# Fused linear attention and mixture of experts: choices in pieces of 4 and 12 tiles, queries divided before the product, third dense step ahead of the first routed expert, its rows in two loads

## What was changed

- **Choices in unequal pieces.** `HALVES = 2` becomes `PIECES = ((0, 1), (1, 3))`: the first piece is one group (4 tiles), the second three groups (12 tiles). GpSimd waits for both slot rows of a piece, and its gates, before the piece's first scatter. The experts' first slot is added by a matmul into the same PSUM place as the count; `slots` makes both choices at once. DVE runs `gates(1)` and `slots(1)` before `early_hidden(0, 1)` and the last two splits of `xT`; before, `gates(1)` was last.
- **The start reordered.** Group 0 goes alone to the logits. GpSimd normalises one tile of groups 1 and 2; group 3 is normalised after the first slots. The weight preparation for the attention moves behind `slots(0)`. The second root no longer needs a variance of its own.
- **The tile loop.** Values are copied before the exponential, PE also waits for `pre_ready`, state products run five tiles behind (`KV_LAG = 5`), and the state of the first batch is made inside the loop (`STATE_IN_QKV = 6`).
- **Queries divided ahead of the product.** Denominators come from queries times key sums; queries (still untransposed in `pre`) are divided, transposed again, and multiplied with a state that already contains the output projection (`mixed`): four rounds of four tiles instead of eight of two.
- **Third dense step.** `EARLY = 3`, `KEPT_ASIDE = 2`: the third dense step runs between the attention and the first routed step and is added straight from PSUM; one dense step is left behind the last expert.
- **Rows of the first expert in two loads**, of 3 and 2 tiles.

```diff
-EARLY = 2
-KV_LAG = 4
+EARLY = 3
+KEPT_ASIDE = 2
+KV_LAG = 5
-HALVES = 2
+STATE_IN_QKV = 6
+QUERIES_IN_QKV = {4: 0, 6: 1}
+PIECES = ((0, 1), (1, 3))
 # SyncE
-            for r in range(R):
+            sp.dma_start(rows[:, 0:split, :], x_slots_tiles[:, 0, 0:split, :]).then_inc(first_rows_in, 16)
+            sp.dma_start(rows[:, split:ST, :], x_slots_tiles[:, 0, split:ST, :]).then_inc(rows_in[0], 16)
+            for r in range(1, R):
 # GpSimd
+            normalise(1)                       # one tile of group 1; xT_lo of group 0; normalise(2); w1_lo
...
+            for h, (g0, ng) in enumerate(PIECES):
+                pool.wait_ge(gates_ready, h + 1)
+                pool.wait_ge(slots_ready, h + 1)
 # ScalarE, start
+            gap_power(0); transposed(2); early_gelus(0, 0); normalise(3); upper_transposed(1)
+            transposed(3); upper_transposed(2); early_gelus(0, 1)      # then the bias copies
+            upper_transposed(3); gap_power(1); early_gelus(1, 0); early_gelus(1, 1)
 # ScalarE, tile loop
+                act.wait_ge(pre_ready, 2 * u + 1)
+                scaled_values(2 * u)
                 act.wait_ge(pre_ready, 2 * u + 2)
+                scaled_values(2 * u + 1)
                 nc.scalar.activation(expo[...], pre[...], ACT.Exp, ...)
-                scaled_values(2 * u)
-                scaled_values(2 * u + 1)
 # VectorE
+            choose(0); gates(0); slots(0); normalise(3); lower_transposed(1)
+            # wqkv_g, wqkv_hi, wqkv_lo; early_hidden(0, 0)
+            choose(1)                          # then inv2
+            gates(1)
+            slots(1)
             early_hidden(0, 1)
+            lower_transposed(2)
             lower_transposed(3)
-            slots(1)
             early_hidden(1, 0)
             early_hidden(1, 1)
-            gates(1)
...
+            inverse(0); share(0); key_columns(1); inverse(1); share(1); states(1)
+            inverse(2); share(2); add_projection(0); inverse(3); share(3)
+            add_projection(1); add_projection(2); add_projection(3)
+            dense_gates()
+            early_hidden(KEPT_ASIDE, 0); early_hidden(KEPT_ASIDE, 1)
+            add_early(KEPT_ASIDE)
             split_rows(0)
 # TensorE
+            transpose_group(0); logits_group(0); transpose_group(1); logits_group(1); transpose_group(2)
             early_product(0, 0, 0)
+            places(0)
             early_product(0, 0, 1)
             logits_group(2)
+            transpose_group(3)
+            early_product(0, 1, 0)
             logits_group(3)
+            early_product(0, 1, 1)             # then the bias product
+            early_product(1, 0, 0..1)
+            places(1)
+            early_product(1, 1, 0..1)          # needs early_hidden(0, 1)
             early_results(0)
...
+            kv_tile(11); queries(2); transpose_state(0); sums_of_keys(0); kv_tile(12); kv_tile(13)
+            mix_state(0); sums_of_keys(1); kv_tile(14); kv_tile(15); queries(3)
+            transpose_shares(0); transpose_shares(1); sums_of_keys(2); sums_of_keys(3)
+            transpose_state(1); project(0); transpose_shares(2); mix_state(1); project(1)
+            transpose_shares(3); project(2); project(3)
+            for c in range(FC):
+                for h in range(2):
+                    early_product(KEPT_ASIDE, c, h)
+            early_results(KEPT_ASIDE)
             transpose_slots(0)
```

More of the change, by code:

```diff
@@ L33 @@
 DROPPED = 16384.0
+COUNTED = 128
 PARTS = ((0, 3), (3, 2))
@@ L67, in moe_attention_block @@
     U = T // 2
[L70 to L74, removed]
+    assert B * 2 == G and T == 16
     sum_tiles, sums_with = [], {}
@@ L81, in note_sum @@
         sums_with[name] = len(sum_tiles)
-    for kind, u in pieces:
-        if kind == "projection":
-            note_sum((kind, u), (2 * u, 2 * u + 1))
+    for g in range(G):
+        note_sum(("projection", g), tuple(range(g * GROUP, (g + 1) * GROUP)))
+    for j in range(GROUP):
+        note_sum(("early", KEPT_ASIDE), (all_token_steps[KEPT_ASIDE][1] + j,))
     for s in range(S):
@@ L716, in slots @@
-                nc.vector.tensor_scalar(of_half(kept, h), before[:, :, 0], float(CAP), None,
+                dve.wait_ge(places_ready, h + 1)
+                place = place_bank[h]
+                link(nc.vector.tensor_tensor(of_piece(drop, h), place, of_piece(slot_limit, h), ALU.is_ge))
+                link(nc.vector.scalar_tensor_tensor(of_piece(slot_all, h), of_piece(drop, h), DROPPED, place,
+                                                    ALU.mult, ALU.add))
+                tiles = tiles_of[h]
@@ L959, in logits_group, with places @@
+                if g in (PIECES[0][1] - 1, G - 1):
                     ins.then_inc(logits_ready, 1)
-            def earlier_choices(h):
+            def places(h):
                 pe.wait_ge(assigned_ready, h + 1)
-                before = before_bank[h]
-                t0 = h * TH
-                nc.tensor.matmul(before, earlier[:, :], assigned[:, t0:t0 + TH, :], start=True, stop=False)
-                for t in range(t0 + TH - 1):
+                place = place_bank[h]
+                t0, t1 = tiles_of[h].start, tiles_of[h].stop
+                nc.tensor.matmul(place, ones_bf[:, :], first_slot[:, t0:t1, :], start=True, stop=False)
+                nc.tensor.matmul(place, earlier[:, :], assigned[:, t0:t1, :], start=False, stop=False)
+                for t in range(t1 - 1):
@@ new lines, in transpose_shares, with project @@
+            def transpose_shares(g):
+                pe.wait_ge(share_ready, g + 1)
+                for j in range(GROUP):
+                    ins = nc.tensor.transpose(bank_h[g][:, j * P:(j + 1) * P], pre[:, g * GROUP + j, 0:D], ident[:, :])
+                ins.then_inc(shareT_raw, 1)
+            def project(g):
+                b = g // (G // B)
+                pe.wait_ge(shareT_ready, g + 1)
+                pe.wait_ge(mixed_ready, b + 1)
+                if g < 2:
+                    pe.wait_ge(qT_ready, G)
+                for j in range(GROUP):
+                    t = g * GROUP + j
+                    ins = nc.tensor.matmul(projection_bank[g][:, j * D:(j + 1) * D], qT[:, t * P:(t + 1) * P],
+                                           mixed[b][:, :], start=True, stop=True)
+                ins.then_inc(proj_raw, 1)
@@ new lines, in _ @@
+            kv_tile(11)
+            queries(2)
+            transpose_state(0)
+            sums_of_keys(0)
+            kv_tile(12)
+            kv_tile(13)
+            mix_state(0)
+            sums_of_keys(1)
+            kv_tile(14)
+            kv_tile(15)
+            queries(3)
+            transpose_shares(0)
+            transpose_shares(1)
+            sums_of_keys(2)
+            sums_of_keys(3)
+            transpose_state(1)
+            project(0)
+            transpose_shares(2)
```

456 lines of the change are left out of this document (251 added, 205 removed).

## The computation

```python
def attn(x, gamma, beta, Wqkv, Wout):          # x here is xn
    qkv = layer_norm(x, gamma, beta) @ Wqkv     # 16 heads of 8
    q, k = elu(q) + 1, elu(k) + 1
    kv = einsum('bhld,bhle->bhde', k, v)
    out = einsum('bhld,bhde->bhle', q, kv) / (einsum('bhld,bhd->bhl', q, k.sum(axis=2)) + 1e-6)[..., None]
    return x + out @ Wout

def ffn(x, Wg, W1, W2):                         # 2048 tokens, 8 experts, 2 choices
    top_v, top_i = top_k(x @ Wg.T, 2); gates = softmax(top_v)
    pos = cumsum(onehot(top_i)) - 1             # place of a choice in its expert's queue
    keep = pos < 640                            # capacity of an expert
    inp, gate = split(expert_batches @ W1)      # 128 -> 2 x 256
    exp_out = (gelu(inp) * gate) @ W2           # 256 -> 128
    return sum over the two choices of where(keep, gate, 0) * exp_out[expert, pos]

out = x + attn(xn) + ffn(xn)
```

## The kernel as it stood

| | us |
|---|---|
| device time, median of 3 runs | 143.47 (143.26 to 143.69) |
| profiled execution, span from first to last instruction | 141.6 |
| PE busy | 108.6 (77%) |
| DVE busy | 93.5 (66%) |
| POOL busy | 75.1 (53%) |
| ACT busy | 68.8 (49%) |

### Profiler output for the unedited kernel

How to read it: one execution, slowest core, us unless ns; L and a number is a source line. 1 busy time by engine, 2 the same in 40 slices (tenths; PEclk the granted TensorE clock), 3 DMA queues, 4 the chain that set the end, 5 groups by cost and what they waited for, 6 DMA issues and landing times.

```text
span 141.6 us, 2294 instructions
## 1 busy us (share of the span) xinstructions
PE 108.6 (77%) x705; PEld 97.6 (69%) x705; DVE 93.5 (66%) x299; ACT 68.8 (49%) x164; POOL 75.1 (53%) x92
## 2 busy tenths in 40 slices
PE   0039999999888884898399999999999988965000
PEld 0029769788777763786298999999999987655000
DVE  0699787696576867897337587897757330463991
ACT  0478773346558751323536666767766644410000
POOL 7700707777787787770000277877877777730000
PEclk9999999999999999999959999999999999999755
DMA  3999999999511111114990011111111111696487
GB/s 98 247 329 287 284 370 326 354 347 300 163 42 59 39 64 54 44 59 108 316 283 8 0 56 37 56 58 39 56 58 58 39 56 56 191 306 187 145 237 219
DMA packets 31980, 21.35 MB, mean 151 GB/s; under 512 B 2224, under 2 KB 29872, under 8 KB 31968
## 3 DMA queue, kind: packets, MB, share of 16 engines
q1 hardware_dynamic: 29104, 16.41, 41.3%
q0 software_dynamic: 2144, 4.53, 9.5%
q10 hardware_dynamic: 720, 0.27, 0.8%
HBM read 10.04 MB, written 11.15 MB: 150 GB/s over the span
## 4 chain that ended last, share of the span: by engine, by line
PE 35%; POOL 22%; DVE 13%; issue 11%; DMA 11%; ACT 2%; SPq 1%; POOLq 1%; DVEq 0%; ACTq 0%
POOL y_rows L447 20%; PE bank_h L935 5%; DMA y_last<-rows,target_i 5%; PE bank_h L937 4%; PE bank_h L936 4%; DMA qT<-y_last 3%; PE bank_x L1105 3%; PE bank_y L1047 3%; DMA xs<-in_x 3%; PE bank_x L1016 3%; PE bank_y L956 2%; PE bank_a L956 2%; POOL y_last L447 2%; DVE pre L763 2%; DVE stats L632 2%
## 5 line engine op out<-in xcount | busy, mean ns | idle before, releaser
L447 POOL DMA_INDIRECT y_rows<-rows,target_i x30 | 30.0, 1000 | 25.6 <-ACT rows L588 17.1
L434 POOL DMA_INDIRECT x_slots<-xa,slot_i x32 | 32.6, 1019 | 14.3 <-issue 9.4
L901 DVE TENSOR_TENSOR hid<-gelu,bank_h 128x384 f32<-128x384 f32 (+2 forms) x32 | 16.3, 510 | 19.2 <-ACT gelu L605 19.1
L1157 PE MATMUL bank_y<-w_sb,hid 128*128 128x128 f32 x172 | 21.9, 276 | 2.3 <-issue 2.3
L1157 PEld LDWEIGHTS bank_y<-w_sb,hid 128*128 128x128 f32 x172 | 21.0, 191 | 2.8 <-issue 2.7
L935 PE MATMUL bank_h<-xg_hi,w_lo 128*128 128x384 f32 (+1 forms) x56 | 20.1, 359 | 1.4 <-DVE xg_lo L852 1.2
L605 ACT ACTIVATE gelu<-bank_h 128x384 f32<-128x384 f32 (+2 forms) x32 | 14.7, 459 | 12.0 <-PE bank_h L937 11.2
L937 PE MATMUL bank_h<-xg_hi,w_hi 128*128 128x384 f32 (+1 forms) x56 | 18.0, 321 | 0.0
L936 PE MATMUL bank_h<-xg_lo,w_hi 128*128 128x384 f32 (+1 forms) x56 | 17.9, 320 | 0.0
L588 ACT ACTIVATE rows<-bank_y,gate_slot 128x128 f32<-128x128 f32 x35 | 10.6, 366 | 10.7 <-PE bank_y L1157 10.7
L935 PEld LDWEIGHTS bank_h<-xg_hi,w_lo 128*128 128x128 f32 x56 | 11.1, 197 | 2.0 <-DVE xg_lo L852 1.6
(11 more groups left out here) (156 smaller groups left out, 241.0 us busy)
## 6 DMA issues: line engine op xcount, KB each, us to landing
x_slots<-vacant SPq DMA_DIRECT2D x7, 340.0 KB, 6.7
rows<-x_slots SPq DMA_DIRECT2D x7, 340.0 KB, 5.7
w_raw<-in_w SPq DMA_DIRECT2D x4, 512.0 KB, 7.3
y_rows<-zeros SPq DMA_DIRECT2D x2, 1024.0 KB, 12.2
expo<-y_rows SPq DMA_DIRECT2D x8, 256.0 KB, 7.3
xs<-in_x SPq DMA_DIRECT2D x4, 256.0 KB, 4.5
y_last<-zeros SPq DMA_DIRECT2D x1, 1024.0 KB, 10.9
qT<-y_last SPq DMA_DIRECT2D x4, 256.0 KB, 3.8
```

Source lines behind the costliest of these rows:

```text
L434: nc.gpsimd.indirect_dma_start(x_slots, bass.IndirectOffsetOnAxis(ap=slot_i[:, k, t:t + 1], axis=0), xa[:, t, :], None,).then_inc(rows_out ...
L447: nc.gpsimd.indirect_dma_start(y_rows if r < R - 1 else y_last, bass.IndirectOffsetOnAxis(ap=target_i[:, n:n + 1], axis=0), rows[:, n, 0:D ...
L901: nc.vector.tensor_tensor(hid[s % 2][:, c, 0:cols], gelu[i % 2][:, 0:cols], bank_h[2 * c + 1][:, 0:cols], ALU.mult).then_inc(hid_ready, 1)
L1157: ins = nc.tensor.matmul(bank_y[:, j * D:(j + 1) * D], hid[s % 2][:, c, j * P:(j + 1) * P], w2_sb[:, e, c, :], start=(c == 0), stop=(c == ...
```

## Measured

Change in run time: -1.2%.

Over 20 executions of each kernel the changed one takes 143.03 us in the median, the one before 143.59; the ratio of the comparable executions is 0.9881 (95%: 0.9846 to 0.9917). So it is about 1.2% faster, 1.7 us, as the forecast said (141.8 / 143.47 = 0.988). That the change gains is clear of the noise; how much is not known better than 0.7 to 1.2%.

The account below looks back on a forecast made before the run. The end was taken as the first result scatter plus 61.3 us, with token scatter and attention chains meeting ahead of it. First products +0.35 and clock -2.0 gave -1.65: 143.47 to 141.8 us, range 138.9 to 145.3.

Parts of the forecast that it names:

- first token scatter: Start of POOL's token scatter: at 20.7, 0.8 us earlier than before, after waiting for the clearing stores to land.
- The hole in POOL's scatter: Token scatter, between its 8th and 9th DMA: POOL idles about 2.3 us because the later gates and slots come late.
- the wait of PE for `hid`: Ahead of the later dense products: PE idle from about 30.2 to 33.6, as DVE runs hid after gates and slots.
- the rows hidden by the other chain: First routed step: token rows land at 69.1, just before their transposes at 69.4, so the attention chain hides them by 0.3.
- a granted clock of 1.00 in the first routed step: Sign of being right: PE going straight from dense step to expert keeps its clock up, saving 2.0 us.
- a result scatter that never starves: POOL's result scatter: once begun, no idle between experts; such idle would mean PE, not POOL, paces the end.
- rival B: Later dense products: the idle gap cools PE, half the following 3.5 us is lost, 1.75; time 143.55; chance 0.20.
- the attention counted as DVE's rounds: Loop end to dense products: DVE's instructions give 6.9 to the last division, 8.8 in all, ending at 63.3.
- The slow clock costs 2.0: First routed step of the kernel before: products to evacuation took 7.8 at 1.2 GHz, against 5.8 for a warm step.
- the tail hangs on the landing of the last scatter: End of the program: removing a dense step there gains nothing, 0 to -0.3 us.
- the scatter's frame: POOL's result scatter: 35 indirect DMAs, 34 spacings of 1.30 us, 44.25 in all, expected to stay.
- rival C: Attention and first expert: PE stays at 1.2 GHz throughout; 145.6 us, or 145 with only part; chance 0.20 together with a starved POOL.

Follow-up runs that it names:

- pieces_8_8: The changed kernel with the choices again in two equal pieces of 8 tiles: 145.12 us, ratio 1.0089 to the kernel before.
- b_again: The kernel before, run once more unaltered for a second profile: 146.13 us in its one execution.
- before_short: The kernel before with its last dense step left out (expert 0 not computed for the last four tiles): 142.09 us, ratio 0.9844 to the kernel before.
- hid_gates: The changed kernel with hid ahead of gates and slots, the later gates' exponential before the bias copies, counts between two dense products: 139.74 us, ratio 0.9698 to the kernel before.
- dense_last: The changed kernel with the third dense step back behind the last routed expert: 141.97 us, ratio 0.9857 to the kernel before.

## Afterwards

### Why the prediction was right in sum and wrong in its terms

Its points against the changed kernel's rows:

| | forecast | measured |
|---|---|---|
| first token scatter | 20.7 | 19.90 |
| second piece's first scatter, POOL idle | 33.6, 2.3 | 32.63, 2.68 |
| last token scatter ends | 65.1 | 63.54 |
| first tile of the loop | 36.8 | 37.42 |
| end of the loop | 54.5 | 54.32 |
| attention, to the dense products | 8.8 | 12.04 |
| first routed products | 71.2 | 74.49 |
| these to the evacuation | 5.8 | 6.65 |
| first result scatter | 78.7 | 82.81 |
| tail | 17.0 or 0.3 less | 14.32 |

**Right.** The hole in POOL's scatter; the wait of PE for `hid` (forecast 30.2 to 33.6, measured 30.18 to 32.66); the rows hidden by the other chain; a granted clock of 1.00 in the first routed step; and a result scatter that never starves. After the wait the clock was down, as rival B had it, and a clock of 0.5 near 34 was one of the forecast's own signs of being wrong: from the first of these products to the loop 4.76 us pass instead of the 3.2 reckoned, 1.56 lost where B said 1.75. B's price was paid, and `hid` a little early (0.94) paid part of it back. B's reason, the wait, is not shown. The Trainium skill (TensorE: Matmul & The Clock Gate, HAM oscillation) says that waiting between bursts drops the clock; this gap agrees, 2.48 idle and then 0.50. But the 3.25 of pieces_8_8 were followed by products 0.23 apart, so a wait of this length need not lower it. The row against B, a wait of 1.89 that left the clock up, was one execution: in b_again and before_short the same wait (1.90 and 1.89) is followed by a granted clock of 0.50 from 58 to 60. The first token scatter came 0.8 early for another reason than the one forecast: here DVE's normalisation released it, and the clearing stores only in the other profile, at 20.32.

**Wrong at the front: the attention counted as DVE's rounds, "8.8".** The forecast put 6.9 from the end of the loop to the last division; it took 9.27 (63.59 - 54.32). From there to the dense products it put about 1.8; it took 2.77. I had listed DVE's instructions, and given PE 0.55 for a projection. PE's share of the new form is larger than I saw: a product at full fp32 is recorded as two matmul instructions per tile, 8 for four tiles, and the key sums with their 16 columns cost as much each as the 128 of the projection (0.96 and 1.06 for eight). hid_gates, with a granted clock of 1.00 throughout, still needs 11.16 (51.85 to 63.01). So 2.4 of the 3.2 are the stage itself, waits of DVE for PE and ACT, and 0.9 is what the lower clock cost. A window of the changed kernel in which it holds for part of the time:

```profile
62.00:66.00 4.00, 4.00 (x30) 4.00 (x28) 2.56 (x5) 1.95 (x4) 1.24 (x2) 0.77 0.13 37
```

**Mis-sized: the first routed step at the lower clock.** "The slow clock costs 2.0": 5.8 was taken from a later step, 6.66 less 0.9 for another step's products. The first routed step has no such products between, but it waits for its splits instead (0.61 at 77.70). At the higher clock it takes 6.60 to 6.65, so the clock was worth 1.2.

**Wrong at the end: "the tail hangs on the landing of the last scatter, so I count that at nothing".** From the earlier trace rows I saw that the fetch started 7.0 behind the last scatter and took it for the bound. DVE's rows of the kernel before would have shown otherwise:

```profile
129.55 1.12 DVE L884 SCALAR_TENSOR_TENSOR xs<-bank_y,gate_dense,xs 128x128 f32<-128x128 f32 x4 [2.16 <-PE bank_y L1157]
130.59 4.89 DVE L788 TENSOR_TENSOR xs<-xs,expo 128x512 f32<-128x512 f32 x8
135.40 1.28 DVE L788 TENSOR_TENSOR xs<-xs,qT 128x512 f32<-128x512 f32 x2
136.87 1.53 DVE L788 TENSOR_TENSOR xs<-xs,qT 128x512 f32<-128x512 f32 x2 [0.18 <-DMA qT<-y_last]
```

The additions of the last dense step and twelve more follow each other there with one wait of 0.18 for a landing. The bound was PE's second dense step and DVE's chain behind it, and the change had taken one of these steps away: -2.7, where the forecast put nothing.

So 4.1 too little at the front stand against 2.7 too much at the tail and 0.4 in the scatter's frame; in the span the forecast missed by 1.05, in the first ratio by nothing. That is luck: two errors that have nothing to do with each other had opposite signs. The first result scatter alone stood near rival C's (78.7 + 3.75 = 82.45), and partly for C's reason: 1.56 behind the gap and 0.9 in the attention are more than the 1.6 of half clock at which C was to decide. C's other half, a first routed step at the lower clock, did not come, and the shorter tail hid the rest. On the table load, where the Trainium skill (ScalarE: Activation LUTs, What ACT_TABLE_LOAD costs) counts 2.66 us and the forecast took the row's 1.28, the rows stay with 1.28: ACT loads at 28.01 and starts the exponential at 29.30.

**What stays open.** Which part of the change gives the 1.2% can be said for the tail (before_short, dense_last) and for the unequal pieces (pieces_8_8); that the new attention alone is faster or slower than the old one was not run. Nor is it settled why the clock falls in some executions and not in others, nor whether the wait for `hid` lowers it.

### What to carry to other kernels

Read the end of a program by who waits last on the engine that writes the output: a late transfer is no bound if the engine that consumes it never waits for it. When work is reshaped from one engine's few long instructions into another's many short ones, count the instructions that the profile would list on both, by what one costs and not by its columns. And look at each queue for what a reordered step is now standing behind: one line (`hid` ahead of gates and slots) was worth more than the change.

### What the runs showed of the hardware that was not expected

The granted clock listed for a stretch early in a program can disagree with the products. In pieces_8_8 the view of windows gives 1.00 for 26 to 28, while the products of 512 columns stand 0.43 apart there, as they do at a listed 0.50 elsewhere; from 30.4 on they stand 0.23 apart. For the start, the spacing tells more.

The level changes between executions of one order. Behind PE's two short waits (0.35 and 0.71) the changed kernel had 0.60 in 60 to 62 and 0.54 in 62 to 64, though PE was busy without idle from 57.72 on; hid_gates, with the same two waits ahead, had 1.00 in every stretch from 52 to 64. This is likely part of why executions of one kernel lie 2 to 3% apart, and it is why a single profile decides little here about differences of a microsecond.
